# First attention: the key's spread read from PSUM, made anew by a product per slot, and one bank for the products with v

## The chip, the cores and the metric

The kernel runs on one core of one Trainium2 chip. The core has a matrix engine (TensorE, PE in the rows), VectorE (DVE), ScalarE (ACT), GpSimd (POOL) and the DMA queues, here driven by SyncE (SP). The engines run side by side, each its own instructions in order, and meet only at semaphores. SBUF is the working memory; PSUM has eight banks of 128 x 512 float32, written by PE and read by DVE and ACT. The metric is the device time of one execution in microseconds; the time before is the median of 3 runs.

## The reference, cut to what matters

Two sequences of 2048 tokens with 128 features go through an attention and a mixture of 16 experts (4 chosen per token) with two shared ones. The change is in the first of the two attentions:

```python
h = _layernorm(x) * (1 + ca) + sa
q, k, v = linear(h, Wq, bq), linear(h, Wk, bk), linear(h, Wv, bv)
scores = einsum('bid,bjd->bij', q, k) / sqrt(d)
qp = linear(h, Wtq, btq)                        # a position (x, y) per token
diff = qp[:, :, None, :] - qp[:, None, :, :]
dist_sq = sum(diff * diff, -1)
forward_bias = 0.5 * (1 + cos(arctan2(diff[..., 1], diff[..., 0])))
valid = (dist_sq <= mean + 1.25 * std) & causal
masked = where(valid * forward_bias == 0, -inf, scores)
context = softmax(masked) @ v
```

Of the bias only its being zero counts: that is so where the difference in x is negative and that in y very small beside it. The kernel computes a "measure" per pair of query and key for it: a huge multiple of |dy| (the rise) less one of dx. The minimum of the measure, of the threshold less the distance, and of zero is the penalty that is added to the scores.

## The kernel before, in words

**Rows, chunks and slots.** A batch's 2048 queries are 16 rows of 128. Row i sees (i+1) blocks of 128 keys, in chunks of up to four blocks (512 keys): rows 0 to 3 have one chunk, 4 to 7 two, 8 to 11 three, 12 to 15 four, 40 chunks in all (CHUNKS, NCH). The last chunk of a row is the diagonal one and has 128, 256, 384 or 512 keys. Time is cut into 47 slots per attention (SLOTS). Slot n starts chunk n and carries on with earlier ones: EXP_AT, TURN_AT and PRODUCT_AT say in which slot a chunk's exponential, its transposes and its products with v come, FINISH_AT in which slot a row is finished. Each engine has its own function attention(b, n), and run() calls them slot by slot, so each engine's order is written out by hand. The first attention (b = 0) runs alone; the second runs beside the mixture of the first batch.

**What a slot does, by engine.** PE: distance of chunk n (line 923, and 925 on the diagonal), scores (814 to 816, three products of float16 halves), transposes of the probabilities of a chunk started some slots ago (948), their products with v (963), each a product per block. DVE: first finish(b, n), which divides a row's sum by its weight and adds it to x (1314, 1315, 1319); then the measure of chunk n (1333), the penalty (1339), score plus penalty with the row's maximum (1344); at a row's last chunk the negated maximum (1349); behind a finish the statistics of the second norm (1190, 1191); in some slots parts of the routing (ROUTE_AT: slots 37 to 42, lines 1395 to 1461) and copies of the turned weights (1385, COMB_AT: slots 44 to 46). ACT: copy of the transposed probabilities (708), exponential (714), the rise of chunks up to three slots ahead (645). POOL: shares of the residual (lines 503 to 538), weights of the experts, and from slot 32 (POOL_FROM) the measure in DVE's place (546), which ACT prepares (651).

**The key's spread.** xb and yb hold, in every partition, the huge multiples of the keys' x and y, 128 x 2048 float32 each in SBUF. PE makes them once per batch before the slots, from the bfloat16 features frT and a selector (lines 904 and 907), and DVE and ACT copy them (1299, 692). The measure of line 1333 reads xb and the rise (in row), both in SBUF.

**Banks.** ring(b, which, n) gives the bank: scores 0 and 3, distance 1 and 4, transposes 2 and 5, products with v 7 and 6, the first and the second in turn for b = 0, always the first for b = 1. For the products with v it alternates by row. behind(b) is how many uses back a bank's last reader must be done: 2 for b = 0, 1 for b = 1. So the first product of row i (line 963, g = 0) waits in the first attention for the finish of row i-2 (row_ready, line 960).

**Behind the slots.** The routing's weights are turned by PE (994) in slots 44 to 46, copied by DVE (1385), stored to memory and loaded again by SP for each expert; POOL multiplies them into the experts' hidden values (589), and the mixture begins.

Of the kernel before, what the change touches and what calls it, by code (L numbers as in the profile page):

```python
# [18 lines left out]
ALU = mybir.AluOpType  # L19
# [3 lines left out]
P = 128  # L23
# [3 lines left out]
W = 512  # L27
# [106 lines left out]
def build(nc, hs, Wq, bq, Wk, bk, Wv, bv, Wo, bo, Wtq, btq, Wfq, bfq, router_w, router_b,  # L134
# [3 lines left out]
    with ctx:  # L138
# [3 lines left out]
        def sem(name):  # L142
            return ctx.enter_context(nc.semaphore(name))
# [119 lines left out]
        rise_ready = sem("rise_ready")  # L263
        dx_ready = sem("dx_ready")
        measure_ready = sem("measure_ready")
        max_ready = sem("max_ready"); probs_ready = sem("probs_ready")
        probs_turned = sem("probs_turned"); turned_copied = sem("turned_copied")
        turned_used = sem("turned_used"); row_ready = sem("row_ready")
# [42 lines left out]
        def ring(b, which, n):  # L311


            first, second = ((0, 3), (1, 4), (2, 5), (7, 6))[which]
            return bank[second if b == 0 and n % 2 else first]

        def by_pool(b, m):

# [466 lines left out]
        def _(pe):  # L785
# [42 lines left out]
            def inputs(b, k):  # L828
# [67 lines left out]
                if k in (SPREAD, SPREAD + 1):  # L896
# [3 lines left out]
                    for g in (2 * (k - SPREAD), 2 * (k - SPREAD) + 1):  # L900
# [5 lines left out]
                            pe.wait_ge(spread_ready[0], CH * b + g)  # L906
                        mm(bank[2][:, :], selx[:, :], lot, start=True, stop=True).then_inc(spread_made[0], 1)

            def attention(b, n):
                lag = behind(b)  # L910
                if n == 0:
                    pe.wait_ge(spread_ready[0], CH * (b + 1))
                    pe.wait_ge(spread_ready[1], CH * (b + 1))
                    pe.wait_ge(v_ready, CH * (b + 1))
                if n < NCH:

                    i, c = CHUNKS[n]
                    w = min(W, (i + 1) * P - c * W)
                    if n >= lag:
                        pe.wait_ge(dist_used, NCH * b + n - lag + 1)  # L920
                    d = ring(b, 1, n)
                    diag = c == CHUNKS_ROW[i] - 1
                    last = mm(d[:, 0:w], flT[:, i * P:(i + 1) * P], frT[:, c * W:c * W + w], start=True, stop=not diag)  # L923
                    if diag:
                        last = mm(d[:, w - P:w], minus[:, :], causal[:, :], start=False, stop=True)
                    last.then_inc(dist_made, 1)
                    if n >= lag:
                        pe.wait_ge(scores_masked, NCH * b + n - lag + 1)
                    pair(ring(b, 0, n)[:, 0:w], [qT[:, h, i * P:(i + 1) * P] for h in range(2)],
                         [kT[:, h, c * W:c * W + w] for h in range(2)]).then_inc(scores_made, 1)  # L930
                if n in TURN_AT:

                    m = TURN_AT[n]
                    i, g = CHUNKS[m]
                    pe.wait_ge(probs_ready, NCH * b + m + 1)
                    if m >= lag:
                        pe.wait_ge(turned_copied, NCH * b + m - lag + 1)

                    norms, combs = sum(at < n for at in SHIFT_AT), sum(at < n for at in COMB_AT)
                    if norms:  # L940
                        pe.wait_ge(h_ready, 2 * CH * b + CH + norms)
                    if n > LOGITS_AT:
                        pe.wait_ge(sig_ready, 2 * b + 1)
                    if combs and b == 0:
                        pe.wait_ge(comb_copied, combs)
                    for k in range(min(PER, i + 1 - g * PER)):
                        j = g * PER + k
                        last = pe.transpose(ring(b, 2, m)[:, k * P:(k + 1) * P],  # L948
                                            row[:, i % ROWS, j * P:(j + 1) * P], ident[:, :])
                    last.then_inc(probs_turned, 1)  # L950
                if n in PRODUCT_AT:

                    m = PRODUCT_AT[n]
                    i, g = CHUNKS[m]
                    pe.wait_ge(turned_copied, NCH * b + m + 1)
                    if i == 0 and b:

                        pe.wait_ge(comb_copied, CH)
                    if g == 0 and i >= lag:
                        pe.wait_ge(row_ready, BLK * b + i - lag + 1)  # L960
                    for k in range(min(PER, i + 1 - g * PER)):
                        j = g * PER + k
                        last = mm(ring(b, 3, i)[:, 0:P], ptr[:, m % 2, k * P:(k + 1) * P], v[:, j, :],  # L963
                                  start=(j == 0), stop=(j == i))
                    last.then_inc(turned_used, 1)
                if n in SHIFT_AT or n == LOGITS_AT or (n in COMB_AT and b == 0):

                    turned = sum(at <= n for at in TURN_AT)
                    if b == 0 and n in SHIFT_AT and (turned - 1) % 2:
                        turned -= 1  # L970
                    pe.wait_ge(turned_copied, NCH * b + turned)
                if n in SHIFT_AT:
                    turn_norm(b, 1, SHIFT_AT[n])
                if n == LOGITS_AT:
                    logits(b, EARLY, bank[2])
                if n in COMB_AT and b == 0:
                    if COMB_AT[n] == 0:
                        pe.wait_ge(comb_ready, 1)
                    else:
                        pe.wait_ge(comb_copied, COMB_AT[n])  # L980
                    turn_weights(COMB_AT[n], bank[2])
# [108 lines left out]
        def _(dve):  # L1090
# [231 lines left out]
            def attention(b, n):  # L1322
                if n < NCH:
                    i, c = CHUNKS[n]
                    L = (i + 1) * P
                    o = row[:, i % ROWS, :]

                    if by_pool(b, n):
                        dve.wait_ge(measure_ready, pooled(b, n))
                    else:  # L1330
                        lot = slice(c * W, min((c + 1) * W, L))
                        dve.wait_ge(rise_ready, NCH * b + n + 1)
                        step(dve.scalar_tensor_tensor(out=o[:, lot], in0=xb[:, lot], scalar=nxi[:, i:i + 1],  # L1333
                                                      in1=o[:, lot], op0=ALU.add, op1=ALU.subtract, reverse1=True))
                        settle()
                    w = min(W, L - c * W)

                    dve.wait_ge(dist_made, NCH * b + n + 1)
                    dve.scalar_tensor_tensor(out=pen[:, n % 2, 0:w], in0=ring(b, 1, n)[:, 0:w], scalar=0.0,  # L1339
                                             in1=o[:, c * W:c * W + w], op0=ALU.min, op1=ALU.min)\  # L1340
                       .then_inc(dist_used, 1)
                    dve.wait_ge(dist_used, NCH * b + n + 1)
                    dve.wait_ge(scores_made, NCH * b + n + 1)
                    dve.tensor_tensor_reduce(o[:, c * W:c * W + w], ring(b, 0, n)[:, 0:w], pen[:, n % 2, 0:w],  # L1344
                                             float(P) ** -0.5 / QK_UP ** 2, -3.0e38, ALU.add, ALU.max,
                                             mx[:, i, c:c + 1]).then_inc(scores_masked, 1)
                    if c == CHUNKS_ROW[i] - 1:
                        dve.wait_ge(scores_masked, NCH * b + n + 1)
                        dve.tensor_reduce(nmx[:, i:i + 1], mx[:, i, 0:c + 1], X, ALU.max, negate=True)\  # L1349
                           .then_inc(max_ready, 1)  # L1350
                if n in FINISH_AT:
                    i = FINISH_AT[n]
                    dve.wait_ge(row_ready, BLK * b + i + 1)
                    stats(b, i)
                if n in ROOT_AT:
                    ask_root(slice(ROOT_AT[n] * PER, (ROOT_AT[n] + 1) * PER), ROOTS * b + 3)
                if n in SPLIT_AT:
                    split_input(b, SPLIT_AT[n])
                if n in ROUTE_AT:
                    routing(b, EARLY, ROUTE_AT[n])  # L1360
                if n in COMB_AT and b == 0:
                    copy_weights(COMB_AT[n], bank[2])
                if n in (DOWN_LOW_AT, DOWN_LOW_AT + 1) and b + 1 == NB:

                    lot = slice(0, PIECE) if n == DOWN_LOW_AT else slice(PIECE, EX)
                    dve.wait_ge(wd_high_ready, 1)
                    dve.scalar_tensor_tensor(out=wd_low[:, lot, :], in0=wd[:, lot, :], scalar=W_UP,
                                             in1=wd_high[:, lot, :], op0=ALU.mult, op1=ALU.subtract)\
                       .then_inc(wd_ready, 1)
# [208 lines left out]
```

## Time and profile before

| | before |
|---|---|
| median of 3 runs | 657.49 us (657.36 to 658.61) |
| profiled execution | 656.01 us |
| its span, first to last instruction | 654.2 us |
| mean granted clock of TensorE | 0.96 |
| busy: PE, DVE, ACT, POOL | 566.1, 506.1, 362.7, 369.3 us |
| chain that ended last | PE 43%, DVE 34%, ACT 8% |
| of it lines 1333 / 1339 / 1344 (DVE) | 5% / 4% / 3% |

The span is some 2 us less than the execution's time; the median lies 1.5 us above the profiled one. The first attention fills about 68 to 194 us. Busy time counts an engine's instructions, for PE also the tails of pipelined products, so the cost of a product in a full pipe is read from one start to the next. Times in the rows are microseconds from the span's start.

### The profile page before, as it was taken

The page shows a single profiled execution, that of the slowest core. Times are in us where ns is not written, and L with a number is a line of the kernel's source. Part 1 is how long each engine was busy: PE and PEld are TensorE (multiplying, and loading weights), DVE is VectorE, ACT ScalarE, POOL GpSimd, SP SyncE. Part 2 cuts the span into 40 slices and gives each one's busy share as a digit, 9 for nine tenths or more (in the row PEclk, how much of TensorE's full clock was granted, in tenths as well). Part 3 has the DMA queues.
Part 4 walks back from the last instruction along what each step waited for, and adds up shares of the span by engine and source line. Part 5 has one row for each costly group of instructions (what it writes and reads, how often), then busy time and mean ns, then how long its engine had stood idle before and what let it go on. Part 6 is the DMA issues. An engine that isn't in the chain of part 4 may idle for free.

```text
span 654.2 us, 10977 instructions
## 1 busy us (share of the span) xinstructions
PE 566.1 (87%) x3524; PEld 340.9 (52%) x3524; DVE 506.1 (77%) x1448; ACT 362.7 (55%) x722; POOL 369.3 (56%) x349
## 2 busy tenths in 40 slices
PE   1867877888877799898989999899898699999995
PEld 1845345555653454454545555555464365656563
DVE  3387899998786788647776576757977989898987
ACT  0623666778642634447676767684446355555552
POOL 4559547855104552879976677744224265656563
PEclk9996699998987899999999999999999999999999
DMA  6601000000005321131112111121100000000000
GB/s 183 167 2 36 2 1 1 2 1 1 2 11 110 81 76 42 67 92 63 52 50 65 66 65 33 49 77 53 50 1 17 1 1 18 3 18 1 17 2 17
DMA packets 21840, 26.01 MB, mean 40 GB/s; under 512 B 2628, under 2 KB 11864, under 8 KB 21784
## 3 DMA queue, kind: packets, MB, share of 16 engines
q1 hardware_dynamic: 21784, 25.33, 13.7%
q8 instruction: 28, 0.46, 0.3%
q14 instruction: 28, 0.23, 0.1%
HBM read 23.09 MB, written 2.23 MB: 39 GB/s over the span
## 4 chain that ended last, share of the span: by engine, by line
PE 43%; DVE 34%; issue 9%; ACT 8%; POOL 3%; SPq 1%; DMA 1%; DVEq 0%; ACTq 0%; POOLq 0%
PE bank L1064 7%; PE bank L814 7%; PE bank L815 6%; PE bank L816 6%; DVE row L1333 5%; DVE stage L1547 4%; PE bank L963 4%; ACT stage L754 4%; DVE pen L1339 4%; DVE row L1344 3%; DVE ysb L1526 2%; PE bank L948 2%; PE bank L853 2%; PE bank L923 2%; PE bank L836 1%
## 5 line engine op out<-in xcount | busy, mean ns | idle before, releaser
L603 POOL TENSOR_TENSOR gp<-stage,gp 128x512 f16<-128x512 f32 x72 | 83.6, 1162 | 73.5 <-ACT gp L771 73.5
L589 POOL TENSOR_TENSOR sw<-hid,gp 128x512 f32<-128x512 f32 x64 | 81.9, 1280 | 73.3 <-DVE hid L1473 67.5
L754 ACT ACTIVATE stage<-bank 128x512 f32<-128x512 f32 x144 | 84.8, 589 | 23.3 <-PE bank L816 23.0
L1473 DVE SCALAR_TENSOR_TENSOR hid<-stage,bank 128x512 f32<-128x512 f32 x72 | 49.2, 684 | 58.1 <-ACT stage L754 57.6
L771 ACT CAST gp<-stage 128x512 f16<-128x512 f32 x72 | 44.5, 618 | 72.8 <-DVE stage L1547 72.8
L708 ACT COPY ptr<-bank 128x512 f32<-128x512 f32 (+2 forms) x80 | 41.5, 519 | 76.6 <-PE bank L948 75.9
L546 POOL TENSOR_TENSOR row<-row,dx 128x512 f32<-128x512 f32 (+3 forms) x48 | 55.2, 1154 | 47.3 <-ACT dx L651 47.1
L1064 PE MATMUL bank<-stage,wd 128*128 128x512 f32 x144 | 75.0, 603 | 5.3 <-DVE ysb L1478 5.3
L963 PE MATMUL bank<-v,ptr 128*128 128x128 f32 x544 | 75.9, 280 | 3.7 <-DVE x L1319 3.6
L963 PEld LDWEIGHTS bank<-v,ptr 128*128 128x128 f32 x544 | 69.5, 196 | 6.1 <-issue 4.8
L1526 DVE SCALAR_TENSOR_TENSOR ysb<-bank,comb,ysb 128x128 f32<-128x128 f32 x240 | 67.0, 341 | 0.1
L814 PE MATMUL bank<-row,gp 128*128 128x128 f16 x288 | 52.2, 220 | 12.4 <-DVE ysb L1526 9.0
L1547 DVE SCALAR_TENSOR_TENSOR stage<-bank,stage 128x512 f32<-128x512 f32 x72 | 49.7, 690 | 16.2 <-ACT stage L754 13.4
L714 ACT ACTIVATE row<-row,nmx 128x512 f32<-128x512 f32 (+2 forms) x80 | 52.7, 659 | 14.6 <-DVE nmx L1349 14.5
L814 PE MATMUL bank<-h,wu 128*128 128x512 f16 x144 | 55.4, 385 | 5.1 <-DVE stage L1503 5.0
L814 PE MATMUL bank<-h,wg 128*128 128x512 f16 x144 | 55.4, 385 | 0.2
L815 PE MATMUL bank<-h,wg 128*128 128x512 f16 x144 | 55.3, 384 | 0.0
L816 PE MATMUL bank<-h,wg 128*128 128x512 f16 x144 | 55.3, 384 | 0.0
L815 PE MATMUL bank<-h,wu 128*128 128x512 f16 x144 | 55.2, 384 | 0.0
L816 PE MATMUL bank<-h,wu 128*128 128x512 f16 x144 | 55.1, 383 | 0.0
L948 PE MATMUL bank<-ident,row 128*128 128x128 f32 x272 | 45.9, 286 | 10.4 <-ACT row L714 5.8
L1503 DVE TENSOR_TENSOR stage<-bank,sw 128x512 f32<-128x512 f32 x64 | 43.9, 686 | 14.2 <-POOL sw L589 10.3
(256 smaller groups left out, 1318.3 us busy)
## 6 DMA issues: line engine op xcount, KB each, us to landing
gp<-shares SPq DMA_DIRECT2D x64, 256.0 KB, 3.1
out_x<-x SPq DMA_DIRECT2D x8, 256.0 KB, 2.3
stage<-in_L_ffn_gate_w SPq DMA_DIRECT2D x1, 576.0 KB, 7.5
stage<-in_L_ffn_up_w SPq DMA_DIRECT2D x1, 576.0 KB, 4.3
stage<-in_L_ffn_gate_w SPq DMA_DIRECT2D x1, 448.0 KB, 7.1
stage<-in_L_ffn_up_w SPq DMA_DIRECT2D x1, 448.0 KB, 3.5
row<-in_L_wmod SPq DMA_DIRECT2D x1, 384.0 KB
stage<-in_L_ffn_sh_gate_w SPq DMA_DIRECT2D x1, 128.0 KB, 5.7
```

The lines of the kernel that those rows point to most:

```text
L546: pool.tensor_tensor(o, o, dx[:, pooled(b, m) % 2, 0:w], ALU.subtract).then_inc(measure_ready, 1)
L589: pool.tensor_tensor(sw[:, s % 2, :], hid[:, s % 2, :], wb[:, n % HELD_WEIGHTS, :], ALU.mult)\
L603: pool.tensor_tensor(gp[:, n % HELD, 1, :], act_g[:, s % 2, :], gp[:, n % HELD, 0, :], ALU.subtract)\
L754: act.activation(sg[:, s % 2, :], gate_bank(s)[:, :], func, scale=half_of / (H_UP * W_UP))\
L814: mm(out_bank, weights[0], data[0], start=start, stop=False)
L815: mm(out_bank, weights[0], data[1], start=False, stop=False)
L816: return mm(out_bank, weights[1], data[0], start=False, stop=stop)
L948: last = pe.transpose(ring(b, 2, m)[:, k * P:(k + 1) * P], row[:, i % ROWS, j * P:(j + 1) * P], ident[:, :])
L963: last = mm(ring(b, 3, i)[:, 0:P], ptr[:, m % 2, k * P:(k + 1) * P], v[:, j, :], start=(j == 0), stop=(j == i))
L1064: mm(bank[6][:, :], wd[:, d % EX, :], act_g[:, d % 2, :], start=(d % EX == 0), stop=(d % EX == EX - 1)).then_inc(down_made, 1)
L1526: last = dve.scalar_tensor_tensor(out=own, in0=y, scalar=weight, in1=own, op0=ALU.mult, op1=ALU.add)
L1547: dve.scalar_tensor_tensor(out=act_g[:, s % 2, :], in0=up_bank(s)[:, :], scalar=G_UP / (H_UP * W_UP), in1=sg[:, s % 2, :], op0=ALU.mult, o ...
```

## The change

In the first attention, for slots 0 to 31 only (those where DVE does the measure), PE makes the part of the key's spread that the slot's chunk needs anew, in bank 6, by one product of the selector with frT (spread_keys), up to 512 columns. DVE's measure reads it there in place of xb. Two semaphores order it: key_spread (PE has made it) and key_used (DVE has read it). PE issues the spread of slot 0 at the beginning of slot 0, and that of slot n+1 at the end of slot n's work on rows, behind the products with v; for n > 0 it first waits until DVE's measure of the slot before has read the bank. The measure's settle (a wait for DVE's own instruction) becomes a wait on key_used.

Bank 6 was the second bank of the products with v. They now use bank 7 alone, for all rows of the first attention, and the first product of row i waits for the finish of row i-1. xb is still made and copied: ACT reads it for the measures of POOL.

```diff
-            return bank[second if b == 0 and n % 2 else first]
+            return bank[second if b == 0 and n % 2 and which != 3 else first]
...
+            def spread_keys(n):
+
+                i, c = CHUNKS[n]
+                w = min(W, (i + 1) * P - c * W)
+                if n:
+                    pe.wait_ge(key_used, n)
+                mm(bank[6][:, 0:w], selx[:, :], frT[:, c * W:c * W + w], start=True, stop=True).then_inc(key_spread, 1)
+
...
+                if n == 0 and b == 0:
+                    spread_keys(0)
...
-                    if g == 0 and i >= lag:
-                        pe.wait_ge(row_ready, BLK * b + i - lag + 1)
+                    if g == 0 and i:
+                        pe.wait_ge(row_ready, BLK * b + i)
...
+                if b == 0 and n + 1 < POOL_FROM:
+                    spread_keys(n + 1)
...
-                        step(dve.scalar_tensor_tensor(out=o[:, lot], in0=xb[:, lot], scalar=nxi[:, i:i + 1],
-                                                      in1=o[:, lot], op0=ALU.add, op1=ALU.subtract, reverse1=True))
-                        settle()
+                        dve.wait_ge(key_spread, n + 1)
+                        dve.scalar_tensor_tensor(out=o[:, lot], in0=bank[6][:, 0:lot.stop - lot.start],
+                                                 scalar=nxi[:, i:i + 1], in1=o[:, lot], op0=ALU.add,
+                                                 op1=ALU.subtract, reverse1=True).then_inc(key_used, 1)
+                        dve.wait_ge(key_used, n + 1)
```

## Rows read from the trace of the kernel before

**Rows 1.** Busy time by stretch: engine's us and instructions, clock, DMA; slots 0 to 31.

```profile
66.00:155.00 89.00, 72.51 (x430) 45.23 (x429) 83.34 (x210) 62.55 (x142) 57.70 (x52) 0.94 0.00 1
```

**Rows 2.** Groups by form, DVE, 60 to 200 us: busy us, mean ns | idle before.

```profile
L1333 DVE SCALAR_TENSOR_TENSOR row<-xb,nxi,row 128x512 f32<-128x512 f32 x21 | 20.7, 986 | 0.0
...
L1333 DVE SCALAR_TENSOR_TENSOR row<-xb,nxi,row 128x128 f32<-128x128 f32 x4 | 2.6, 639 | 0.5 <-ACT row L645 0.5
...
L1339 DVE SCALAR_TENSOR_TENSOR pen<-bank,row 128x512 bf16<-128x512 f32 x28 | 19.3, 690 | 3.0 <-PE bank L923 2.2
...
L1339 DVE SCALAR_TENSOR_TENSOR pen<-bank,row 128x128 bf16<-128x128 f32 x4 | 1.2, 291 | 0.1
```

**Rows 3.** Lines 1333 and 1339: ns min/median/max, first and last start, forms.

```profile
L1333 DVE SCALAR_TENSOR_TENSOR row<-xb,nxi,row x32: 318/830/1684, 68.7 to 153.0; 128x512 f32<-128x512 f32 x21, 128x128 f32<-128x128 f32 x4, 128x256 f32<-128x256 f32 x4, 128x384 f32<-128x384 f32 x3
...
L1339 DVE SCALAR_TENSOR_TENSOR pen<-bank,row x80: 279/680/693, 69.6 to 461.8; 128x512 bf16<-128x512 f32 x56, 128x128 bf16<-128x128 f32 x8, 128x256 bf16<-128x256 f32 x8, 128x384 bf16<-128x384 f32 x8
```

**Rows 4.** Timeline: start, us, engine, line [idle before]; POOL beside a measure, and another.

```profile
91.10 1.28 POOL L520 TENSOR_TENSOR share<-share,terms 128x512 f32<-128x512 f32 x1
...
91.37 1.43 DVE L1333 SCALAR_TENSOR_TENSOR row<-xb,nxi,row 128x384 f32<-128x384 f32 x1
...
117.36 0.74 DVE L1333 SCALAR_TENSOR_TENSOR row<-xb,nxi,row 128x512 f32<-128x512 f32 x1
```

**Rows 5.** Timeline of PE, a slot in which it never waits.

```profile
124.50 0.38 PE L923 MATMUL bank<-frT,flT 27*128 27x512 bf16 x1
124.82 0.39 PE L814 MATMUL bank<-kT,qT 128*128 128x512 f16 x1
...
125.48 0.38 PE L948 MATMUL bank<-ident,row 128*128 128x128 f32 x2
125.70 1.06 PE L963 MATMUL bank<-v,ptr 128*128 128x128 f32 x8
126.69 0.39 PE L923 MATMUL bank<-frT,flT 27*128 27x512 bf16 x1
```

**Rows 6.** Timeline, PE's weight load ahead of a distance product: what released it.

```profile
90.77 0.09 PEld L923 LDWEIGHTS bank<-frT,flT 27*128 27x128 bf16 x1 [0.66 <-DVE pen L1339]
```

**Rows 7.** Busy time by stretch, as rows 1: first slots, slots 28 to 31, mixture's start.

```profile
70.00:74.00 4.00, 4.00 (x14) 1.52 (x13) 3.83 (x10) 1.87 (x6) 3.77 (x4) 0.50 0.00 0
144.60:155.40 10.80, 9.43 (x62) 6.13 (x60) 10.32 (x26) 9.64 (x22) 6.86 (x7) 1.00 0.01 2
200.00:207.00 7.00, 6.36 (x17) 2.98 (x18) 4.82 (x21) 1.89 (x3) 3.81 (x3) 0.54 0.82 140
```

**Rows 8.** Timeline of ACT: the rise of chunk 4.

```profile
75.71 0.71 ACT L645 ACTIVATE row<-yb,nyi 128x512 f32<-128x512 f32 x1
```

**Rows 9.** Timeline, slots 38 to 41: row 14's first products, finish of row 13, PE idle.

```profile
172.67 1.06 PE L963 MATMUL bank<-v,ptr 128*128 128x128 f32 x8
...
173.73 0.35 DVE L1319 SCALAR_TENSOR_TENSOR x<-bank,rinv,x 128x128 f32<-128x128 f32 x1
...
180.29 0.66 PE L948 MATMUL bank<-ident,row 128*128 128x128 f32 x4 [2.28 <-ACT row L714]
```

**Rows 10.** Timeline, slots 42 to 46: PE, finish of row 14, turn and last copy of weights.

```profile
183.09 1.92 PE L963 MATMUL bank<-v,ptr 128*128 128x128 f32 x8
184.80 1.06 PE L948 MATMUL bank<-ident,row 128*128 128x128 f32 x4
185.65 1.21 PE L963 MATMUL bank<-v,ptr 128*128 128x128 f32 x8
...
186.68 0.35 DVE L1319 SCALAR_TENSOR_TENSOR x<-bank,rinv,x 128x128 f32<-128x128 f32 x1
...
189.42 0.60 PE L994 MATMUL bank<-ident,comb 128*16 128x128 f32 x4 [0.62 <-DVE comb L1461]
...
193.70 0.68 DVE L1385 COPY combT<-bank 16x512 f32<-16x512 f32 x1
```

**Rows 11.** Timeline of PE: its first product after the wait for the mixture's shares.

```profile
200.64 0.61 PE L814 MATMUL bank<-h,wu 128*128 128x512 f16 x1 [4.55 <-DVE stage L1503]
```

More of the change, by code:

```diff
@@ L265, in build @@
         measure_ready = sem("measure_ready")
+        key_spread = sem("key_spread"); key_used = sem("key_used")
         max_ready = sem("max_ready"); probs_ready = sem("probs_ready")
```

## The prediction, made before the change was built

> **What bounds the kernel now.** I read the busy table by stretches first. Between 66 and 155 us, where slots 0 to 31 of the first attention run, VectorE (DVE) is busy 83.34 of 89 us, TensorE (PE) 72.51, ScalarE (ACT) 62.55 and GpSimd (POOL) 57.70 [rows 1]: this stretch is DVE's. Then the rows by form. The measure (line 1333, both tensors in SBUF) takes 986 ns at 128x512 and 639 at 128x128; the penalty (line 1339) is the same operation with one tensor in PSUM and takes 690 and 291 [rows 2]. Over all its instances the penalty never takes more than 693 ns, the measure up to 1684 [rows 3]. The measure is stretched where POOL works beside it: 1.43 us for 384 columns, begun while POOL was in an operation, but 0.74 us for 512 columns elsewhere [rows 4]. After 175 us another thing bounds: DVE routes the tokens, PE has gaps, and what ends last is a string of DVE operations up to the weights of the mixture [rows 9, 10].
>
> **The measure, from PSUM.** 32 measures (slots 0 to 31) get the penalty's form and should get its price: 21 x (986 - 690) = 6.2 us and 4 x (639 - 291) = 1.4 us [rows 2]; the seven of 256 and 384 columns, by the same subtraction in the same view, 3.3 us. Together 10.9 us of DVE time. DVE's instructions stay as many: the wait on key_used takes the place of the settle. The wait on key_spread is new, and everything DVE does in the slot is queued behind it: penalty, maximum and, for the next rows, finish.
> The Trainium skill, State Buffer, SBUF: two separate sides, has one port pair that DVE with two SBUF inputs and GpSimd take in turns, the loser waiting; this trace agrees, by the 693 against the 1684 ns. The Trainium skill, VectorE: DVE Perf Modes, The TRN2 errata, speaks against the change: it gives 58 cycles of fixed cost from SBUF and 120 from PSUM, which would make 32 reads some 2 us dearer (an estimate from that page); the undisturbed 0.74 us from SBUF beside 0.69 from PSUM shows no such surcharge, so the sum has none.
>
> **The spread on PE.** 32 products (27 rows, up to 512 columns) are added. The nearest row is the distance product of line 923, of the same form: 0.32 us from its start to the start of the scores behind it. In the same rows the scores take 0.66, two transposes 0.22 (four 0.44) and a four-block product with v 0.99 [rows 5]. So a full slot costs PE 2.4 us, and 2.7 with the spread. DVE's plain slot is three operations of 0.69, 2.07 us [rows 2]; a row has some 1.3 us more (finish, statistics, negated maximum), and PE's slots are shorter where the chunk on the diagonal is. So per row they come close: row 11 costs PE 8.1 us, DVE 7.5 and a split of h2 besides. Before, PE was a slot ahead: it issued the distance of slot n+2 once the penalty of n was through [rows 6]. The spread of slot n+1 waits for the measure of n, so that lead is gone. I walked slots 18 to 30 with these prices. DVE comes for the next spread 1.4 us after its measure (penalty, maximum); the spread is there 0.45 us after PE is through with its products or DVE with the measure, whichever is later; DVE had to wait once, 0.2 us. So for slots 12 to 29 I book DVE's saving in full: the instances there come to 5.6 us.
>
> **The first slots.** Until about 76 us TensorE is granted half its clock (0.50, that is 1.2 GHz, from 70 to 74), and PE is busy 4.00 of 4 us there [rows 7]. Spreads cost it some 0.5 us each at that clock, PE's transposes come later, ACT's copies behind them, and behind those ACT's rises, for which the measure waits. DVE's own saving in slots 0 to 3 is 2.5 us; the walk gives 1.0 at the start of slot 4, since rise 4, which ended at 76.4 [rows 8], moves about 1 us later. With 1.5 of slots 4 to 11 (the 1.43 us measure and one of 1.22) I book 2.5 of DVE's 4.2.
>
> **Slots 28 to 33.** ACT is busy 9.64 of 10.80 us there [rows 7], so of DVE's last 1.7 us, of which 0.8 are in the 5.6 already, no more comes through. PE without its lead turns the last chunk of row 12 later, and ACT's copy, exponential and the shift of the third norm come behind it: 0.6 us. Sum: 2.5 + 5.6 - 0.6 = **7.5 us gained** by slot 33. Bounds: 5 (PE's slots binding in the four-chunk rows) and 9 (ACT and the start cost nothing).
>
> **One bank for the products with v.** Line 315's second bank goes for all sixteen rows, also those after slot 31, and row i may start its products only when row i-1 is finished (line 1319). Behind that wait PE has its next spread, distance, scores and transposes queued. Up to slot 34 the finish is there before PE has done the first three parts of its slot, or costs up to 0.9 us that PE can spare. Slot 38: the products of row 14 start at 172.67 and the finish of row 13 ends at 174.08, 1.4 us of wait; but PE idles 2.28 us before 180.29, so it is absorbed [rows 9]. Slot 42 is the trouble. The products of row 15 began at 183.1; the finish of row 14 stands in DVE's queue behind two parts of the routing and ends at 187.03 [rows 10]. From then PE must do, in order: products of chunk 36, transposes 38, products 37, transposes 39, products 38, and only then the turn of the weights, which began at 189.42, 2.4 us behind that finish [rows 10]. At full clock that is three times 0.99 and twice 0.44 [rows 5], and 0.4 for ACT's copy and exponential between the two transposes: 191.3, 1.9 us late. At half clock a product costs 1.7 to 1.8 and transposes 0.85 (183.09 to 184.80 to 185.65) [rows 10]: 194.2, 4.8 late. After an idle of 4.55 us PE resumed at 200.64 [rows 11] and had a mean clock of 0.54 until 207 [rows 7], so it was at half for nearly six; here it would idle 4.0 us. So I take slow work for all but the last product: 1.8 + 0.85 + 1.8 + 0.85 + 0.99 = 6.3 us, the turn at 193.3, **3.9 us late**. From the turn to the third copy of the weights at 193.70 [rows 10], behind which the shares are stored and loaded and the mixture starts, it is one chain, so the delay reaches the end in full.
> The Trainium skill, TensorE: Matmul & The Clock Gate, Part 1, has the array fall to 1.2 GHz after idling; the 0.54 behind the idle time agrees.
> The second attention is unchanged: there the new condition is the old one, and its measures stay on POOL.
>
> **Sum.** -7.5 + 3.9 = -3.6 us. The profiled execution took 656.0 us (span 654.2), the median of the runs is 657.5; the difference is small, and I set the sum against the median: 653.9 us.
>
> **Rivals.**
> A. The tail at full clock, or DVE's saving nearly whole: -7.5 + 1.9 or -9 + 3.9, about 652. For it: the idle time of PE before slot 42 gets shorter, as slot 38 is late. Against: the new wait makes a longer one.
> B. Slower: **PE is what DVE waits for in each slot.** If a slot costs PE 0.5 us more than the rows show (each of its waits may now fall late, since the lead is gone), the full slot is 3.2 us against a mean of 2.35 for DVE; some 5.5 of the 7.5 us are given back, and with the tail's 3.9 it is 2 us slower, 659.5. It decides from a PE slot of about 3.0 us. Against: the walk had about 1 us of slack in most slots.
> C. Half of that: gain 4, tail 3.9; no change, 657.4.
> D. It doesn't do what it says: the measure from PSUM is still stretched (its other tensor and its scalar are in SBUF). Then nothing is gained and the tail is lost: 661. Against it is the penalty's ceiling of 693 ns [rows 3].
>
> **How the numbers follow.** Forecast 0.40 (652.5 to 655.5), A 0.25, B 0.13, C 0.18, D 0.04. The bounds of the terms give -9 + 1.9 = -7.1 (650.4) and -5 + 4.8 = -0.2; C and most of B reach to 659.5. Range 650.4 to 659.5. A measurement of this kernel can tell about 0.2%, 1.3 us, from no change. Faster (under 656.2): the forecast and A, 0.64 (a little of the forecast may fall outside). Slower (over 658.8): B and D, 0.17. The same: C, 0.19.
>
> **What would show it.** Right: the PSUM measure at 690 ns for 512 columns; the shift of the third norm, in slot 32, some 7 us earlier; PE idle for 4 us ahead of row 15's first product, released by the finish of line 1319; the turn of the weights some 6 us behind that finish, against 2.4 before. Wrong: DVE waiting on the spread in most slots (B), measures above 700 ns (D), or a tail that keeps its length, were ACT or the clock to make good what the wait costs.

## The result, and the profile after

| | before | after |
|---|---|---|
| median of 20 runs | 658.39 us (655.41 to 661.1) | 655.92 us (651.08 to 658.89) |
| ratio to before | | 0.9958, 95% interval 0.9941 to 0.9975 |
| profiled execution (span) | 656.01 us (654.2) | 656.92 us (655.1) |
| busy: PE, DVE, ACT, POOL | 566.1, 506.1, 362.7, 369.3 us | 574.2, 497.3, 362.2, 363.6 us |

The kernel became faster by 0.42%, 2.8 us of 658.4 (the medians alone lie 2.5 apart); forecast were 3.6. The two profiled executions show the opposite order, because single executions scatter by several us: the one of before lies 2.4 us under its median, the one of after 1.0 us above. So the traces are compared stretch by stretch, counted from the start of slot 0 (the measure's first instruction, 68.68 us before, 69.00 after). The groups by form of DVE between 60 and 200 us, after, with the columns of [rows 2]:

```profile
L1354 DVE SCALAR_TENSOR_TENSOR pen<-bank,row 128x512 bf16<-128x512 f32 x28 | 19.3, 691 | 4.2 <-PE bank L934 3.4
L1347 DVE SCALAR_TENSOR_TENSOR row<-bank,nxi,row 128x512 f32<-128x512 f32 x21 | 15.6, 745 | 1.6 <-ACT row L646 0.8 <-PE bank L916 0.7
...
L1347 DVE SCALAR_TENSOR_TENSOR row<-bank,nxi,row 128x256 f32<-128x256 f32 x4 | 1.9, 480 | 0.0
...
L1347 DVE SCALAR_TENSOR_TENSOR row<-bank,nxi,row 128x384 f32<-128x384 f32 x3 | 1.8, 612 | 0.0
...
L1347 DVE SCALAR_TENSOR_TENSOR row<-bank,nxi,row 128x128 f32<-128x128 f32 x4 | 1.4, 344 | 0.5 <-ACT row L646 0.5
```

The measure (now line 1347) takes 745 ns for 512 columns where it took 986 [rows 2]. All 32, by line, ns min/median/max:

```profile
L1347 DVE SCALAR_TENSOR_TENSOR row<-bank,nxi,row x32: 331/742/752, 69.0 to 146.6; 128x512 f32<-128x512 f32 x21, 128x128 f32<-128x128 f32 x4, 128x256 f32<-128x256 f32 x4, 128x384 f32<-128x384 f32 x3
```

None goes above 752 ns, where [rows 3] had 1684. But it is not the penalty's 690 either. The sum of the four forms is 20.7 us against 29.9: DVE saves 9.2 us. Slot 31's measure, the last of them:

```profile
146.60 0.48 DVE L1347 SCALAR_TENSOR_TENSOR row<-bank,nxi,row 128x256 f32<-128x256 f32 x1
```

is 77.6 us behind slot 0; before it was 84.4 (153.04 less 68.68). So 6.8 us are gained by there. What PE does from slot 42 on, its timeline after (start, us, engine, line, [idle before <- releaser]), beside [rows 10]:

```profile
176.05 0.66 PE L959 MATMUL bank<-ident,row 128*128 128x128 f32 x4 [0.72 <-ACT row L715]
180.88 2.05 PE L974 MATMUL bank<-v,ptr 128*128 128x128 f32 x8 [4.17 <-DVE x L1332]
182.72 1.06 PE L959 MATMUL bank<-ident,row 128*128 128x128 f32 x4
183.57 1.91 PE L974 MATMUL bank<-v,ptr 128*128 128x128 f32 x8
185.28 1.06 PE L959 MATMUL bank<-ident,row 128*128 128x128 f32 x4
186.13 1.27 PE L974 MATMUL bank<-v,ptr 128*128 128x128 f32 x8
187.24 0.60 PE L1007 MATMUL bank<-ident,comb 128*16 128x128 f32 x4
```

and DVE's finish of row 14, which releases it, with the first copy of the turned weights:

```profile
180.39 0.35 DVE L1332 SCALAR_TENSOR_TENSOR x<-bank,rinv,x 128x128 f32<-128x128 f32 x1
...
187.88 0.68 DVE L1400 COPY combT<-bank 16x512 f32<-16x512 f32 x1 [4.90 <-PE bank L1007]
```

PE idles 4.17 us, released by the finish, then works at half clock, and the weights turn 6.85 us behind the start of that finish, where they had turned 2.74 behind it (186.68 to 189.42) [rows 10]. DVE, which was the last to be ready before, now waits 4.90 us for PE. Of the gain, 4.1 us are given back here; the turn comes 2.5 us earlier than before, counted from slot 0 (118.2 against 120.7), as much as the medians differ.

That these 2.5 us reach the end can't be read from the two traces. From the third copy of the weights (193.70 before, 191.53 after) to the end of the span it is 460.5 us before and 463.6 after, and the ten profiled executions of this document, whose code is the same there, take 459.0 to 465.6. It rests on the medians.

### The profile page after: what moved, and what is told of

The parts are those of the page before. It is cut to its first block, busy times and chain, and to the rows that moved or that the text cites. A ratio compares the mean times of both kernels' runs of the same rounds, so it can differ in the third digit from the quotient of the medians.

```text
span 655.1 us, 11074 instructions
## 1 busy us (share of the span) xinstructions
PE 574.2 (88%) x3556; PEld 343.9 (52%) x3556; DVE 497.3 (76%) x1448; ACT 362.2 (55%) x722; POOL 363.6 (56%) x349
## 4 chain that ended last, share of the span: by engine, by line
PE 59%; DVE 22%; ACT 8%; issue 5%; POOL 3%; SPq 1%; DMA 1%; DVEq 0%; ACTq 0%; POOLq 0%
PE bank L815 11%; PE bank L816 10%; PE bank L817 10%; PE bank L1077 7%; PE bank L974 6%; PE bank L959 3%; PE bank L854 2%; DVE ysb L1541 2%; PE bank L934 2%; ACT xn L634 2%; DVE pen L1354 2%; PE bank L837 1%; DVE row L1359 1%; ACT row L715 1%; ACT row L646 1%
## 5 line engine op out<-in xcount | busy, mean ns | idle before, releaser
L604 POOL TENSOR_TENSOR gp<-stage,gp 128x512 f16<-128x512 f32 x72 | 83.6, 1162 | 73.5 <-ACT gp L772 73.5
L1077 PE MATMUL bank<-stage,wd 128*128 128x512 f32 x144 | 76.6, 614 | 5.3 <-DVE ysb L1493 5.3
L1354 DVE SCALAR_TENSOR_TENSOR pen<-bank,row 128x512 bf16<-128x512 f32 (+2 forms) x80 | 48.5, 606 | 7.3 <-PE bank L934 3.4
```

Source lines behind the costliest of these rows:

```text
L604: pool.tensor_tensor(gp[:, n % HELD, 1, :], act_g[:, s % 2, :], gp[:, n % HELD, 0, :], ALU.subtract)\
L1077: mm(bank[6][:, :], wd[:, d % EX, :], act_g[:, d % 2, :], start=(d % EX == 0), stop=(d % EX == EX - 1)).then_inc(down_made, 1)
```

## The experiments

Each ran beside the kernel before; ratios are to that, with 95% intervals. For the first four the kernel before had a median of 657.51 us, for the last four 658.51.

**The second bank given back once it is free.** After slot 31 no spread needs bank 6.

```diff
-            return bank[second if b == 0 and n % 2 and which != 3 else first]
+            return bank[second if b == 0 and n % 2 and (which != 3 or n >= FREE_FROM) else first]
...
+                    if g == 0 and b == 0 and i == FREE_FROM:
+                        pe.wait_ge(key_used, POOL_FROM)
                     if g == 0 and i:
-                        pe.wait_ge(row_ready, BLK * b + i)
+                        pe.wait_ge(row_ready, BLK * b + i - (b == 0 and i >= FREE_FROM))
```

FREE_FROM is 13.

> The changed kernel, with bank 6 given back to the products with v of rows 13 and 15 (all after the last spread), so that rows 13 to 15 wait only for the row before the last. My theory: the single bank costs about 4 us in slots 42 to 46 and nothing before. Then PE starts row 15's products without an idle time of 4 us, the turn of the weights comes about 2.4 us behind the finish of row 14 as in the kernel before, and the time is about 4 us below the changed kernel and 6.5 below the kernel before: ratio to before 0.990. Rival: the turn of the weights waits for the routing on DVE in any case, and the 4 us are lost elsewhere, in the copies and the slow clock; then the ratio stays at 0.996.

Measured: 652.36 us against 657.51, ratio 0.9914 (0.9884 to 0.9944). The finish of row 14 and the turn of the weights:

```profile
179.88 0.35 DVE L1335 SCALAR_TENSOR_TENSOR x<-bank,rinv,x 128x128 f32<-128x128 f32 x1
```

```profile
182.63 0.60 PE L1010 MATMUL bank<-ident,comb 128*16 128x128 f32 x4
```

2.75 us from one start to the other, that of the kernel before. Slot 31 lies 77.6 us behind slot 0 (66.99 to 144.56), that of the changed kernel. So what the tail lost came from the bank rule for the last rows, all of it. This version's median is 5.2 us under that of the kernel before, and by the ratios (0.9914 against 0.9958, each beside its own runs of the kernel before; the intervals just meet) it is faster than the changed kernel too.

**One bank alone.** The kernel before, with only the bank and its wait changed.

```diff
-            return bank[second if b == 0 and n % 2 else first]
+            return bank[second if b == 0 and n % 2 and which != 3 else first]
...
-                    if g == 0 and i >= lag:
-                        pe.wait_ge(row_ready, BLK * b + i - lag + 1)
+                    if g == 0 and i:
+                        pe.wait_ge(row_ready, BLK * b + i)
```

> The kernel before with only the second part of the change: all products with v of the first attention in bank 7, each row waiting for the finish of the row before; measure from SBUF, no spread products. My theory: slots 0 to 31 are DVE's and do not move, slot 42 costs about 4 us: time 4 us above the kernel before, ratio 1.006. Rival: losing the lead of PE at each row start also costs DVE time in slots 0 to 31, some 0.5 us for each of 12 rows; then 8 to 10 us more, ratio 1.013 or above.

Measured: 662.18 us against 657.51, ratio 1.0071 (1.0038 to 1.0104). Slot 31 is 83.6 us behind slot 0, not later than before (84.4); most of the 0.8 is that the measures of slots 28 and 29 took 0.74 us each and not 1.00 and 1.17. PE's row 15:

```profile
186.03 2.04 PE L963 MATMUL bank<-v,ptr 128*128 128x128 f32 x8 [4.19 <-DVE x L1319]
```

and the turn at 191.70, 6.2 us behind the start of the finish at 185.53. So the one bank costs nothing in slots 0 to 31, although nine rows' first products stand there behind a finish of their own slot, and everything in slot 42.

The 6.2 us are 0.7 less than in the changed kernel's trace, for the same idle time. Of the five traces with bank 7 alone and nothing put into the wait, that of the changed kernel is the longest: 6.85, against 6.17 to 6.26 in the other four, whose PE idled 4.18 to 4.19 us. In the changed kernel PE's granted clock was 0.50 for 6 us from the start of the finish on; here it was back at 1.00 after 4. So the wait cost 3.4 to 4.1 us, and the changed kernel's trace has the upper end.

**The spread made, but not read.** The changed kernel with all its products and waits; the measure reads xb.

```diff
-                        dve.scalar_tensor_tensor(out=o[:, lot], in0=bank[6][:, 0:lot.stop - lot.start],
+                        dve.scalar_tensor_tensor(out=o[:, lot], in0=xb[:, lot],
```

> The changed kernel, all its products and waits kept, but the measure's tensor read from SBUF again. My theory: the gain of the change is only that the measure no longer meets POOL's operations; so here the measure is stretched again to a mean near 0.98 us for 512 columns, slot 31 comes 0 to 1 us later than in the kernel before, and the time is 4 to 5 us above the kernel before, ratio 1.007. Rival: part of the gain comes from the new order of PE's work, which the measure meets at other moments; then the measure is shorter than 0.98 and the ratio is near 1.003 or below.

Measured: 662.25 us against 657.51, ratio 1.0073 (1.0039 to 1.0107), that of the one bank alone. The measure is as long as before the change:

```profile
L1347 DVE SCALAR_TENSOR_TENSOR row<-xb,nxi,row 128x512 f32<-128x512 f32 x21 | 20.4, 970 | 0.0
```

Slot 31 is 83.9 us behind slot 0, against 83.6 with one bank alone, and half a microsecond sooner than before, not 0 to 1 us later as expected. So 32 products on PE and the loss of its lead cost DVE nothing while its measure is long, and the whole gain is the place the measure reads from.

**PE kept busy ahead of row 15.** The changed kernel with 16 products nobody reads.

```diff
+                    if g == 0 and b == 0 and i == BLK - 1:
+                        pe.wait_ge(key_used, POOL_FROM)
+                        for _ in range(16):
+                            mm(bank[6][:, :], qT[:, 0, 0:P], kT[:, 0, 0:W], start=True, stop=True)
                     if g == 0 and i:
                         pe.wait_ge(row_ready, BLK * b + i)
```

> The changed kernel with 16 products of 128x512 (some 3.5 us of PE work that nobody reads) in the free bank 6 ahead of PE's wait for the finish of row 14. It splits the 4 us into a plain wait and a slow clock. My theory: about 1.9 us are the wait and 2.2 the half clock behind 4 us of idle time; so the clock stays at 2.4 GHz from 181 us on, the turn of the weights comes about 4.3 us behind the finish instead of 6.5, and the time is 2.2 us below the changed kernel, ratio to before 0.992. Rival: the clock is not set by that idle time but by the gaps before it; then nothing moves, ratio 0.996.

Measured: 654.34 us against 657.51, ratio 0.9948 (0.9914 to 0.9982). PE's timeline:

```profile
176.06 3.62 PE L973 MATMUL bank<-kT,qT 128*128 128x512 f16 x16
180.32 1.16 PE L978 MATMUL bank<-v,ptr 128*128 128x128 f32 x8 [0.64 <-DVE x L1336]
181.31 0.60 PE L959 MATMUL bank<-ident,row 128*128 128x128 f32 x4
181.75 1.06 PE L978 MATMUL bank<-v,ptr 128*128 128x128 f32 x8
183.30 0.66 PE L959 MATMUL bank<-ident,row 128*128 128x128 f32 x4 [0.49 <-ACT row L715]
183.79 1.06 PE L978 MATMUL bank<-v,ptr 128*128 128x128 f32 x8
184.68 0.60 PE L1011 MATMUL bank<-ident,comb 128*16 128x128 f32 x4
```

Granted clock of this stretch here, and then of the same stretch of the changed kernel (busy us by engine, clock third from the end):

```profile
176.00:187.00 11.00, 9.62 (x67) 6.73 (x64) 6.78 (x28) 3.18 (x7) 0.00 (x0) 1.00 0.02 4
```

```profile
176.00:187.20 11.20, 6.97 (x36) 6.77 (x37) 6.36 (x32) 3.19 (x7) 0.00 (x0) 0.70 0.01 2
```

The finish began at 179.91, the turn comes 4.77 us later: of the 4.1 us, 2.0 are the order of work behind the wait (with ACT's copy and exponential, the 0.49 us of idle time), and 2.1 the clock. In the traces whose turn came 6.17 to 6.26 us behind the finish, the clock's part would be 1.4 to 1.5. The times alone would not settle it: 0.9948 and 0.9958 overlap widely, and 0.992 was expected.

**POOL quiet, before and after.** The shares of the residual for rows 4 to 15 of the first batch are left out in both, so the output lacks them.

```diff
+                if b == 0 and g:
+                    if part_of == 4:
+                        pool.tensor_tensor(share[:, 0, 0:1], share[:, 0, 0:1], share[:, 0, 0:1], ALU.add).then_inc(base_ready, 1)
+                        pool.wait_ge(base_ready, CH * b + g + 1)
+                    return
```

> The kernel before, with POOL's shares of the residual left out for rows 4 to 15 of the first batch (lines 503 to 538 for g = 1 to 3; the output lacks them); one tiny operation keeps the semaphore counting. POOL's work on the weights stays. My theory: the measure is long only where POOL works beside it. Then the measures from SBUF fall from a mean of 986 ns to about 0.78 us for 512 columns (some still meet the weights' splits), some 7 us less in all, and slot 31 comes 6 to 7 us earlier, with time about 6 us below the kernel before, ratio 0.991. Rival: the measure is long for its own reasons (two SBUF tensors, ACT writing the rise beside it); then its mean stays above 0.9 us and the time within 1 us.

> The changed kernel with the same part of POOL's work left out. My theory: the measure from PSUM is independent of POOL, 745 ns as before, so nothing moves before slot 31 and the ratio to the kernel before is that of the change, 0.996, to within 1 us. Rival: POOL's operations cost DVE something beyond the measure (the split of h2 of line 1319, the weights of line 1332); then 1 to 2 us more are gained, 0.993.

Measured: before with a quiet POOL 651.63 us against 658.51, ratio 0.9891 (0.9832 to 0.995); after with a quiet POOL 656.06 us, 0.9969 (0.9937 to 1.0001). The measure from SBUF, beside a quiet POOL:

```profile
L1338 DVE SCALAR_TENSOR_TENSOR row<-xb,nxi,row 128x512 f32<-128x512 f32 x21 | 17.7, 843 | 0.2 <-ACT row L650 0.2
...
L1338 DVE SCALAR_TENSOR_TENSOR row<-xb,nxi,row 128x384 f32<-128x384 f32 x3 | 2.2, 730 | 0.0
```

and from PSUM, beside a quiet POOL:

```profile
L1352 DVE SCALAR_TENSOR_TENSOR row<-bank,nxi,row 128x512 f32<-128x512 f32 x21 | 15.6, 744 | 1.3 <-ACT row L651 0.8 <-PE bank L921 0.5
```

Between slots 0 and 8 the SBUF measures of 512 columns take 0.74 to 0.75 us, the price from PSUM. Six long ones are left: 0.97, 1.07, 1.22 and 1.40 us in slots 9, 10, 11 and 21 began while POOL was in a split of the weights, 1.40 and 1.26 in slots 28 and 31 while it was in a measure of its own (line 551). (Slot 9 has 384 columns, slot 31 has 256.) So the mean over 512 columns is 843 and not the 780 I expected. Slot 31 comes 78.6 us behind slot 0 (84.4 before). From PSUM nothing moves: 77.6, as in the changed kernel. So the measure was long only beside POOL.

The pair also shows what the change costs where it has little to gain. With POOL quiet the changed kernel is 4.4 us slower than the one before (656.06 against 651.63; the two intervals overlap a little). And slot 4 starts 8.6 us behind slot 0 with the spreads and 7.8 without, at measures of the same length (2.2 us for slots 0 to 3): 0.8 us is what the spreads cost there, with PE at half its clock.

**A constant for the scalar.** The changed kernel, the measure without the query's x.

```diff
-                                                 scalar=nxi[:, i:i + 1], in1=o[:, lot], op0=ALU.add,
+                                                 scalar=0.0, in1=o[:, lot], op0=ALU.add,
```

> The changed kernel with the constant 0.0 in place of the per-partition scalar nxi in the measure (so the measure lacks the query's x). It asks where the 55 ns come from by which the measure from PSUM (745 ns for 512 columns) exceeds the penalty (690), of which I had forecast the same. Theory one: the per-partition scalar costs them; then 690 ns here. Theory two: the output in float32 into row, or the bank just written, costs them; then 745 stays. Nothing else moves by more than 1.5 us.

There is one execution of it, of 650.88 us, and no ratio:

```profile
L1347 DVE SCALAR_TENSOR_TENSOR row<-bank,row 128x512 f32<-128x512 f32 x21 | 14.4, 685 | 2.3 <-PE bank L916 1.4 <-ACT row L646 0.8
```

685 ns, the penalty's price: the per-partition scalar costs the 60 ns. Slot 31 lies 77.1 us behind slot 0 (66.81 to 143.87), only 0.5 us earlier for 1.8 us less of DVE's work. The waits for the spread doubled, from 0.7 to 1.4 us: here PE begins to be what DVE waits for.

**The spread from slot 4 on.** The version with the bank given back, slots 0 to 3 measuring from SBUF.

```diff
-                if b == 0 and n + 1 < POOL_FROM:
+                if b == 0 and SPREAD_FROM <= n + 1 < POOL_FROM:
...
+                        if n < SPREAD_FROM:
+                            step(dve.scalar_tensor_tensor(out=o[:, lot], in0=xb[:, lot], scalar=nxi[:, i:i + 1],
+                                                          in1=o[:, lot], op0=ALU.add, op1=ALU.subtract, reverse1=True))
+                            settle()
```

SPREAD_FROM is 4.

> The kernel of e1_bank_back (bank 6 back for rows 13 and 15), with the spread and the PSUM measure only from slot 4 on; slots 0 to 3 measure from SBUF as before. It tests the term of the first slots: there DVE saves 2.5 us in the measures, but PE is at half clock and full. My theory: about 1.2 us of it come through, so slot 4 starts 9.8 us behind slot 0 here against 8.6 in the changed kernel, and the time is 1 us above that of e1_bank_back, ratio 0.993. Rival: the spreads cost at half clock all that the measures save; then slot 4 is no later and the ratio stays at 0.991.

Measured: 651.34 us against 658.51, ratio 0.9899 (0.9866 to 0.9932). Slot 4 starts 9.2 us behind slot 0, between the 8.6 of the changed kernel and the 9.8 of before, and slot 31 78.2 us behind. Half of the expected microsecond is there in the trace; the time doesn't tell this version from the one above (0.9914, 0.9884 to 0.9944). Whether either is better stays open.

## Why the prediction was right, and where it was off

**The bound and the mechanism: right.** Slots 0 to 31 were DVE's, and the measure's surplus was its meeting with POOL. That was argued in the prediction from [rows 3, 4]; the quiet POOL shows it from one side, the unread spread from the other. The Trainium skill, SBUF — State Buffer, SBUF: two separate sides, lets GpSimd and a DVE operation with two SBUF inputs have their shared port pair only in turn; the runs agree: up to 1684 ns with both tensors in SBUF beside POOL, 0.74 us in slots 4, 6, 16 and 26 without it, and from PSUM 745 ns beside the busy POOL and 744 beside the quiet one.

The Trainium skill, VectorE: DVE Perf Modes, The TRN2 errata, gives a read from PSUM 62 cycles more than one from SBUF (120 and 58). They do not appear: 745 ns from PSUM and 0.74 us undisturbed from SBUF. The measurement decides.

**The price of the measure: off by 55 ns each.** The step that failed is "should get its price", the penalty's. The two differ in their scalar, a constant in the penalty and a column of nxi in the measure, and in the type of their output. The scalar costs 60 ns (685 against 745); float32 out, with a constant, takes no longer (685) than the penalty's bfloat16 (691). The prediction had the right row in hand: the 0.74 us of [rows 4] is the measure undisturbed. With it the saving is 9.2 us, not 10.9.

**The spread on PE: right, with more slack than I booked.** The product costs 0.23 us from its start to the start of the distance behind it, not the 0.32 taken from the distance product's row:

```profile
108.09 0.38 PE L916 MATMUL bank<-frT,selx 27*128 27x512 bf16 x1
108.32 0.37 PE L934 MATMUL bank<-frT,flT 27*128 27x512 bf16 x1
108.62 0.39 PE L815 MATMUL bank<-kT,qT 128*128 128x512 f16 x1
```

DVE waited three times for it in the stretch, 0.7 us in all; the walk gave once, 0.2. Rival B, PE as what DVE waits for in each slot, did not come; the run with the constant scalar shows that it was not far.

**The first slots: right.** 1.0 us was booked at slot 4, 1.2 came (9.78 less 8.60 from slot 0); 2.5 by slot 12, 2.3 came. ACT's rise did set slots 3 and 4: the measure of slot 3 waited 0.76 us for it, and that of slot 4 started 0.04 us after its rise had ended:

```profile
74.50 0.75 DVE L1347 SCALAR_TENSOR_TENSOR row<-bank,nxi,row 128x512 f32<-128x512 f32 x1 [0.76 <-ACT row L646]
...
77.60 0.75 DVE L1347 SCALAR_TENSOR_TENSOR row<-bank,nxi,row 128x512 f32<-128x512 f32 x1
```

**Slots 12 to 29 and 28 to 33: right in kind, 1.4 us too large.** Of 5.6 us booked for slots 12 to 29, 4.4 came (slot 30: 6.8 us ahead, less 2.3). That is the mispriced measure: 18 times 55 ns is 1.0 us. The lost lead in slot 32 was booked at 0.6; from slot 31's measure to the shift of the third norm it is 5.41 us against 4.58, 0.8. The shift after, and then before:

```profile
152.01 0.76 ACT L622 ACTIVATE hT<-bank,md 128x512 f32<-128x512 f32 x1
```

```profile
157.62 0.76 ACT L621 ACTIVATE hT<-bank,md 128x512 f32<-128x512 f32 x1
```

So 5.9 us were gained at the shift, against 7.5.

**The one bank: right, place and size.** Forecast were an idle time of 4.0 us ahead of row 15, a turn 6 us behind the finish's end, and 3.9 us lost; the trace has 4.17, 6.5 and 4.1. Row 14's wait in slot 38, 1.4 us, was absorbed as forecast: from the finish of row 13 to that of row 14 it is 12.95 us before and after. The split of the 3.9 into 1.9 of order and 2.0 of clock stands too, measured at 2.0 and 2.1. Four other traces give 3.4 to 3.5 for the whole, so that the clock's part fits to 0.1 us in this one execution is luck. PE idled 4.17 us and was granted half its clock behind it; with the fillers in that time it kept 1.00. The Trainium skill, TensorE: Matmul & The Clock Gate, Part 1, has the clock at 1.2 GHz after idling; these two traces agree.

The sum, with what was measured: 5.9 at the shift and 0.7 that PE's clock happened to give between slots 34 and 38 (below), less 4.1, is 2.5 us at the turn; the forecast was 7.5 less 3.9. Both errors that count lie in the gain. The 0.7 is luck of the two executions and belongs to neither kernel; without it the terms give 1.8 to 2.5 us, with 4.1 or 3.4 for the tail.

## What to carry to other kernels

Price an operation by the undisturbed instance of itself, not by a neighbour of the same name: the form of the scalar alone was 8% here (745 against 690 ns). A bank taken from an accumulator turns a wait for the row before the last into one for the row before; that is free while its reader is prompt, and costs the whole queue of the reader's engine where other work (here the routing) stands ahead of it, so give the bank back where the other use ends. The wait is paid a second time if TensorE's clock falls in it, as it did here in 4.2 us of idle time. And a change that dodges another engine is worth only what that engine disturbs: with POOL quiet this one lost time.

## What the runs showed of the hardware that I had not expected

The time from the finish of row 12 to that of row 13 (slots 34 to 38) was 12.97 to 12.98 us in five profiled executions and 14.5 in three; the kernel before had 13.67, and with a quiet POOL 13.17. The code doesn't decide it: the bank given back has 14.5 alone and 12.98 together with the later spreads, and the changed kernel has 12.98, but 14.5 with the quiet POOL and with the constant. The granted clock of the stretch tells them apart: 1.00 in the five, 0.88 in the three, 0.93 and 0.89 in the last two. Changed kernel, and then the version with the bank given back, both from 10 us behind slot 31's measure on, for 12 us:

```profile
156.50:168.50 12.00, 9.79 (x92) 6.82 (x93) 7.41 (x25) 8.54 (x20) 3.70 (x3) 1.00 0.00 1
```

```profile
154.50:166.50 12.00, 11.26 (x93) 7.86 (x94) 5.99 (x20) 7.70 (x18) 3.64 (x3) 0.86 0.01 1
```

PE has short idle times ahead of it in all of them, and some executions get 1.2 GHz for a while afterwards, others don't. That 1.5 us is as large as half of the effect studied, and likely a part of the scatter of single executions (651 to 659 us for the changed kernel); what decides it was not tried.
